# Attention scores from fp32 row groups with masked, spread queries, and a reordered program for two batches

### Which function is being tuned?

```python
# x: (16, 128, 256); ctx: (16, 128, 256). Per batch: 32 query heads, 8 key heads, D = 8, T = 128
def attention(hidden, ssm, Wq, Wk, Wv, Wsk, Wsv, Wo):      # hidden = layernorm(x), ssm = ctx
    q = heads(concat([ssm, hidden], -1) @ Wq, 32)
    kcat = concat([rep(heads(ssm @ Wsk, 8)), rep(heads(hidden @ Wk, 8))], keys)   # rep: each key head four times
    vcat = concat([rep(heads(ssm @ Wsv, 8)), rep(heads(hidden @ Wv, 8))], keys)
    scores = q @ kcat.T / sqrt(8) + slope[head] * (key_pos - query_pos)
    scores = where(causal and within 64 (ssm) or 32 (hidden) positions, scores, -inf)
    return (softmax(scores) @ vcat) @ Wo
def ffn(x, Wq, keys, e_down, e_up):                        # product keys, E = 2048, 4 heads, top 8
    q1, q2 = (x @ Wq) split in two halves of 64 per head
    s1, i1 = top_k(q1 @ keys[:, :, 0].T, 8);  s2, i2 = top_k(q2 @ keys[:, :, 1].T, 8)
    final_scores, picks = top_k(s1 + s2 over all 64 pairs, 8)
    hidden = silu(x . e_down[picks]) * relu(final_scores)
    return sum(hidden * e_up[picks])
x = x + tanh(g_xattn) * attention(layernorm(x), ctx, ...)
x = x + tanh(g_ffn) * ffn(layernorm(x), ...)
```

### Which lines change?

Masked, spread queries, repeated keys and a new order.

Nothing is placed by DMA on the chip any more, and nothing is split in three. A step `s` is one batch and one half of its key heads (four steps in all). The weights of the keys are repeated four times by VectorE (`spread_wk`), so that the projection gives each key head on 32 partitions; the queries are projected straight to 32 partitions for a key head, and VectorE multiplies them with a mask (`spread_q`) that leaves each of the four query heads its own 8 rows. Scores are then fp32 matmuls over 32 rows, in four row groups, one for each key head; mask and position bias are added by bf16 matmuls from one constant (`cb`) in both passes. The far blocks are put in the masked half of block 0's columns, so that one exponential of 128x1024 serves two key heads. Each batch and half is projected separately, the first ones first. PSUM is two sets of four banks. The matmuls of the first batch's experts stand between the last attention step's stages, the loads of the experts wait for exponentials (`exp_done` 1 and 3), and the warm-up matmuls in the middle are gone. In the cut diff, only the new order of TensorE's list is shown, down to `up_project`.

```diff
--- before.py
+++ after.py
...
+        b0_ps = ps("b0_ps", [128, 4, 512])
+        b1_ps = ps("b1_ps", [128, 4, 512])
+        q_ps = [b0_ps[:, 0, 0:256], b0_ps[:, 1, 0:256]]
+        k_ps = [b0_ps[:, 2, :], b0_ps[:, 3, :]]
+        v_ps = [b0_ps[:, 0, 256:512], b1_ps[:, 2, 0:256]]
+        xn_ps = [b1_ps[:, 0, :], b1_ps[:, 1, :]]
+        warm_ps = b1_ps[:, 3, :]
+        score_ps = [b1_ps, b0_ps, b1_ps, b1_ps]
+        v_sum_ps = [b1_ps[:, 0, :], b0_ps[:, 0, :], b1_ps[:, 0, :], b1_ps[:, 0, :]]
+        out_ps = [b1_ps[:, 1, :], b0_ps[:, 1, :], b0_ps[:, 2, :], b1_ps[:, 1, :]]
+        late_ps = [b0_ps, b1_ps]
+        o_t_ps = [s[:, 2, :] for s in late_ps]
+        wo_ps = [s[:, 3, :] for s in late_ps]
+        xn2_ps = [s[:, 0, :] for s in late_ps]
+        fq_ps = [[s[:, 1, :], s[:, 2, :]] for s in late_ps]
+        sims_ps = [[s[:, 0, :], s[:, 3, :]] for s in late_ps]
+        h_ps = [b0_ps[:, i, :] for i in (1, 3, 2, 0)]
+        coef_ps = b1_ps
+        up_ps = [b0_ps[:, 3, :], b0_ps[:, 0, :]]
...
+            load(ctx_sb[:, :, :, :], ctx_t[:, :, :, :], ctx_loaded)
             load(small[:, :], c_small[:, :], small_loaded)
-            load(wkv_sb[:, :, :, :], wkv[:, :, :, :], wkv_loaded)
             load(wq_sb[:, KC:2 * KC, :], wq[:, KC:2 * KC, :], wq_loaded[1])
-
-            def load_rows(b):
-
-                for lo, hi in ROW_CUTS:
-                    load(k_op[b][R_ALIBI + lo:R_ALIBI + hi, :, :], c_krows[lo:hi, :, :], rows_loaded[b])
-                    load(q_op[b][R_ALIBI + lo:R_ALIBI + hi, :, :, :], c_qrows[lo:hi, :, :, :], rows_loaded[b])
-
-            for b in range(B):
-                load_rows(b)
-            load(k_op[1][R_MAX:R_MAX + N_MAX, :, :], c_ones[:, :, :], max_ones_loaded)
-
-            for b in range(B):
-                place_k(sp, b, LEAD, 0, (0, 1, 2), k_lead_loaded[b])
-                place_k(sp, b, REST, R_REST, (0, 1, 2), k_rest_loaded[b])
-            load(iotas[:, :], c_iota[:, :], iota_loaded)
+            load(cb[:, :], c_bf[:, :], cb_loaded)
+            load(wv_sb[:, :, :], wv[:, :, :], wv_loaded)
             load(gates[:, :], g[:, :], gates_loaded)
             load(wo_sb[:, :, :], wo[:, :, :], wo_loaded)
             load(fwq_sb[:, :, :], fwq.rearrange("(k p) n -> p k n", p=128), fwq_loaded)
             load(keys_sb[:, :, :], keys_t[:, :, :], keys_loaded)
+            load(iotas[:, :], c_iota[:, :], iota_loaded)
+            sp.wait_ge(exp_done, 1)
             load(down_sb[:, :, :], down_t.rearrange("(k p) n -> p k n", p=128), down_loaded)
+            sp.wait_ge(exp_done, 3)
...
+            pool.wait_ge(k_far_set, 1)
             for b in range(B):
-                place_q(pool, b, REST, R_REST, (2, 1, 0), q_rest_loaded[b])
-
-            for half in range(2):
-                heads = slice(NG4 * half, NG4 * half + NG4)
-                for part in range(N_MAX):
-                    pool.wait_ge(max_split, 2 + N_MAX * half + part + 1)
-                    pool.dma_start(q_op[1][R_MAX + part:R_MAX + part + 1, heads].rearrange("r h n t -> r (h n) t"),
-                                   mt_parts[1][:, half, part, :]).then_inc(max_loaded[half], 16)
+                pool.wait_ge(k_ready, NC * (b + 1))
+                for i, n in enumerate(FAR):
+                    pool.tensor_copy(k_far[:, b, :, i, QB * i:QB * i + QB], k_rep[:, b, :, FAR[n]:FAR[n] + QB]).then_inc(k_far_set, 1)
...
+            def exps(s, pairs=range(2)):
+                b, c = divmod(s, NC)
+                for pair in pairs:
+                    if b and pair == 0:
+                        act.wait_ge(pv_done, s - NC + 1)
+                    act.wait_ge(scores_filled, s + 1)
+                    kv = NG4 * c + 2 * pair
+                    nc.scalar.activation(probs[:, kv:kv + 2, :], score_ps[s][:, 2 * pair:2 * pair + 2, :], ACT.Exp).then_inc(exp_done, 1)
...
+            def spread_q(s):
+                b, c = divmod(s, NC)
+                dve.wait_ge(q_projected, s + 1)
+                if s == 0:
+                    dve.wait_ge(small_loaded, 16)
+                q = q_ps[c][:, 128 * b:128 * b + 128].rearrange("p (n q) -> p n q", n=NBLK)
+                v.tensor_tensor(q_own[:, b, c], q.unsqueeze(2).broadcast_to([128, NBLK, NJ, QB]),
+                                own_rows.unsqueeze(1).unsqueeze(3).broadcast_to([128, NBLK, NJ, QB]), ALU.mult).then_inc(q_ready, 1)
...
+            def maxima(s):
+                dve.wait_ge(max_filled, s + 1)
+                src = score_ps[s]
+                v.tensor_reduce(m_neg[s][:, :, 0], src[:, :, 0:KB], AX_X, ALU.max, negate=True)
+                v.tensor_reduce(m_neg[s][:, :, 1], src[:, :, KB:KB + NEAR], AX_X, ALU.max, negate=True)
+                link(v.tensor_reduce(m_neg[s][:, :, 2:4], src[:, :, 192:512].rearrange("p g (n k) -> p g n k", n=2),
+                                     AX_X, ALU.max, negate=True))
+                if s == 0:
+                    dve.wait_ge(cols_set, NS)
+                cols = m_cols[s][:, :].rearrange("p (g r) -> p g r", g=NG4)
+                high = cols[:, :, R_HIGH:R_HIGH + NBLK]
+                link(v.tensor_copy(high, m_neg[s][:, :, :]))
+                v.tensor_tensor(cols[:, :, R_LOW:R_LOW + NBLK], m_neg[s][:, :, :], high, ALU.subtract).then_inc(max_split, 1)
+
+            def max_copy(s):
+                dve.wait_ge(max_turned, s + 1)
+                v.tensor_copy(m_rows[s][:, :], score_ps[s][:, 0, 0:64].bitcast(BF16)).then_inc(max_ready, 1)
...
+            def ctx_project():
+                pe.wait_ge(ctx_loaded, 16)
+                pe.wait_ge(wq_loaded[0], 16)
+                for c in range(NC):
+                    for k in range(KC):
+                        mm(q_ps[c], wq_sb[:, k, 128 * c:128 * c + 128], ctx_sb[:, :, k, :], start=(k == 0), stop=False)
+                pe.wait_ge(wk_spread, 1)
+                for c in range(NC):
+                    to = k_ps[c].rearrange("p (b n a t) -> p a b n t", b=B, a=NSRC, t=QB)[:, 0]
+                    for k in range(KC):
+                        mm(to, wk_rep[:, k, NG4 * c:NG4 * c + NG4].rearrange("p h j d -> p (h j d)"),
+                           ctx_sb[:, :, k, :].rearrange("p b (n t) -> p b n t", t=QB), start=(k == 0), stop=(k == KC - 1))
+
+            def project_q(s):
+                b, c = divmod(s, NC)
+                pe.wait_ge(xn_t_ready, b + 1)
+                if s == 0:
+                    pe.wait_ge(wq_loaded[1], 16)
+                elif b:
+
+                    pe.wait_ge(q_ready, s - 1)
...
+            def max_scores(s):
+                b, c = divmod(s, NC)
+                if s == 0:
+                    pe.wait_ge(cb_loaded, 16)
+                    pe.wait_ge(k_ready, 1)
+                    pe.wait_ge(q_ready, 1)
+                    pe.wait_ge(xn_t_ready, B)
+                elif s == 1:
+
+                    pe.wait_ge(k_ready, NS)
+                    pe.wait_ge(q_ready, NS)
+                    pe.wait_ge(v_ready, 1)
+                elif s == 2:
+                    pe.wait_ge(o_normed, 1)
+                    pe.wait_ge(v_ready, B)
+                else:
+                    pe.wait_ge(exp_done, 2 * s)
+                    pe.wait_ge(o_raw_ready, s)
+                rows = [slice(32 * g, 32 * g + 32) for g in range(NG4)]
+                for g, r in enumerate(rows):
+                    mm(score_ps[s][:, g, :], cb[r, B_EYE:B_EYE + 128], cb[r, B_MASK1:B_MASK1 + 512], start=True, stop=False)
+                for g, r in enumerate(rows):
+                    mm(score_ps[s][:, g, :], cb[r, B_SLOPE + 128 * c:B_SLOPE + 128 * c + 128], cb[r, B_KPOS1:B_KPOS1 + 512], start=False, stop=False)
+                for n, at, width, to in PIECES:
+                    for g, r in enumerate(rows):
+                        last = mm(score_ps[s][:, g, to:to + width], q_own[r, b, c, n].rearrange("p j q -> p (j q)"), k_rep[r, b, c, at:at + width],
+                                  start=False, stop=True)
                 last.then_inc(max_filled, 1)
...
+            def turn_max(s):
+                pe.wait_ge(max_split, s + 1)
+                nc.tensor.transpose(score_ps[s][:, 0, 0:64].bitcast(BF16), m_cols[s][:, :], cb[:, B_IDENT:B_IDENT + 128]).then_inc(max_turned, 1)
+
+            def scores(s):
+                b, c = divmod(s, NC)
+                if s == 0:
+                    pe.wait_ge(k_pad_set, 1)
+                if c == 0:
+                    pe.wait_ge(k_far_set, 2 * b + 3)
+                pe.wait_ge(max_ready, s + 1)
+                rows = [slice(32 * g, 32 * g + 32) for g in range(NG4)]
+                for n in (0, 2, 3, 1):
+                    for g, r in enumerate(rows):
+                        mm(score_ps[s][:, g, 128 * n:128 * n + 128], k_rep[r, b, c, KB * n:KB * n + NEAR], q_own[r, b, c, n].rearrange("p j q -> p (j q)"),
+                           start=(n == 0), stop=False)
+                for i, n in enumerate(FAR):
+                    for g, r in enumerate(rows):
```

(166 more changed lines are left out.)

627 lines of the change are left out of this document (168 added, 459 removed).

### What did one profiled run look like?

The page is one execution under the profiler, slowest core; times in us unless marked ns, Lnnn a source line. Parts: engine busy times, 40 slices in busy tenths (PEclk is TensorE's granted clock), DMA queues, the critical chain, the costliest instruction groups (busy, mean ns, idle before and its releaser), DMA issues.

```text
span 106.3 us, 3098 instructions; the slowest of 8 cores (103.5 to 106.3 us)
## 1 busy us (share of the span) xinstructions
PE 88.0 (83%) x1332; PEld 71.1 (67%) x1334; DVE 61.2 (58%) x221; ACT 31.2 (29%) x67; POOL 9.8 (9%) x20
## 2 busy tenths in 40 slices
PE   7639978400498999878989998989999999999990
PEld 2138877100365777746759897979999968888870
DVE  5700026200085895734443899999999999746001
ACT  4000132555000676226667433235342020000000
POOL 7400004620000000230020000010000000000000
PEclk9999999985557999999999999999999999999999
DMA  2999984686999999620000000000000000000101
GB/s 75 186 249 225 265 176 114 125 120 107 200 224 346 413 344 317 213 95 11 0 9 0 0 6 0 0 0 0 6 3 0 6 6 0 0 6 0 49 0 49
DMA packets 6697, 10.50 MB, mean 99 GB/s; under 512 B 942, under 2 KB 5166, under 8 KB 6294
## 3 DMA queue, kind: packets, MB, share of 16 engines
q1 hardware_dynamic: 5836, 9.50, 33.5%
q10 hardware_dynamic: 432, 0.39, 2.5%
q0 software_dynamic: 416, 0.41, 2.1%
HBM read 8.65 MB, written 0.26 MB: 84 GB/s over the span
## 4 chain that ended last, share of the span: by engine, by line
PE 57%; DMA 14%; DVE 14%; issue 7%; SPq 3%; ACT 1%; POOL 1%; DVEq 0%
PE m_ps L754 15%; PE s_ps L1017 8%; PE far_ps L1045 7%; PE o_ps L1045 7%; DMA shared<-k_parts 6%; PE s_ps L754 5%; DMA other<-mt_parts 5%; DMA ctx_sb<-ctx_t 4%; PE m_ps L978 4%; PE far_ps L811 2%; DVE top_i L601 2%; PE o_ps L811 2%; SPq L298 2%; DVE top_s L592 2%; DVE o_norm L553 1%
## 5 line engine op out<-in xcount | busy, mean ns | idle before, releaser
L1017 PE MATMUL s_ps<-xn_t,down_sb 128*128 128x128 f32 x128 | 15.7, 277 | 0.0
L1017 PEld LDWEIGHTS s_ps<-xn_t,down_sb 128*128 128x128 f32 x128 | 14.9, 192 | 0.4 <-issue 0.2
L392 ACT ACTIVATE probs<-s_ps 128x512 f32<-128x512 f32 x16 | 9.2, 596 | 5.2 <-PE s_ps L754 5.0
L754 PE MATMUL m_ps<-shared 91*128 91x128 bf16 (+3 forms) x40 | 3.8, 262 | 7.4 <-issue 7.4
L754 PEld LDWEIGHTS m_ps<-shared 91*128 91x128 bf16 x40 | 3.5, 132 | 9.3 <-issue 9.3
L433 ACT ACTIVATE hs<-s_ps 128x512 f32<-128x512 f32 x8 | 4.8, 598 | 12.6 <-PE s_ps L1017 12.6
L811 PE MATMUL far_ps<-const-bfloat16-1.0 128*128 128x512 bf16 x17 | 7.6, 585 | 0.9 <-PEq L1208 0.8
L524 DVE TENSOR_REDUCE m_neg<-m_ps 128x2 f32<-128x128 f32 x8 | 2.3, 288 | 10.5 <-PE m_ps L754 10.3
L1045 PE MATMUL far_ps<-up_sb,hs 128*128 128x256 f32 x32 | 7.6, 385 | 0.0
L1045 PE MATMUL o_ps<-up_sb,hs 128*128 128x256 f32 x32 | 7.1, 381 | 0.0
L1045 PEld LDWEIGHTS o_ps<-up_sb,hs 128*128 128x128 f32 x32 | 6.0, 190 | 1.0 <-DVE hs L687 0.2
(11 more groups left out here) (144 smaller groups left out, 166.0 us busy)
## 6 DMA issues: line engine op xcount, KB each, us to landing
down_sb<-down_t SPq DMA_DIRECT2D x1, 2048.0 KB, 15.4
up_sb<-up SPq DMA_DIRECT2D x1, 2048.0 KB, 20.6
wq_sb<-wq SPq DMA_DIRECT2D x2, 256.0 KB, 4.6
shared<-c_qrows SPq DMA_DIRECT2D x1, 512.0 KB
other<-c_qrows SPq DMA_DIRECT2D x1, 512.0 KB
fwq_sb<-fwq SPq DMA_DIRECT2D x1, 512.0 KB, 10.4
shared<-c_krows SPq DMA_DIRECT2D x1, 384.0 KB
other<-c_krows SPq DMA_DIRECT2D x1, 384.0 KB
```

Of the source, the lines that this page charges most:

```text
L392: nc.scalar.activation(probs[:, kv, :], s_ps[:, kv % 2, :], ACT.Exp).then_inc(near_exp, 1)
L754: return nc.tensor.matmul(out, lhs, rhs, start=start, stop=stop, skip_group_check=True)
L1017: last = nc.tensor.matmul(s_ps[:, c % 2, i * T:(i + 1) * T], down_sb[:, k, a * NK:(a + 1) * NK], xn2_t[b][:, k, :], start=(k == 0), stop=( ...
```

### What were the times without the change?

| what | value |
|---|---|
| median of the runs | 108.58 us |
| the runs | 108.17, 108.58, 114.6 us |
| profiled execution, its own time | 108.17 us |
| profiled span, slowest core | 106.3 us |
| spans of the eight cores | 103.5 to 106.3 us |
| TensorE matmul busy | 88.0 us (83%) |
| TensorE weight loads busy | 71.1 us (67%) |
| VectorE busy | 61.2 us (58%) |
| ScalarE busy | 31.2 us (29%) |
| GpSimd busy | 9.8 us (9%) |
| moved by DMA | 10.50 MB in 6697 packets |

### Did it help?

Slower: a run takes 2.5% more time than it did.

The changed kernel takes 1.025 times as long as the kernel before (95% interval 1.013 to 1.037): it is slower, but whether by more than 2% is not settled. Over ten runs each its median was 114.08 us (109.84 to 118.23), against 108.37 us (107.18 to 114.6) for the kernel before. Its profiled execution took 110.12 us, with a span of 108.2 us on the slowest core, against 108.17 and 106.3 us before. Runs in which a whole group of four cores was longer at a lower clock are left out of the ratios, and the profiled execution of the changed kernel is just such a one (mean granted clock 0.983 on cores 0 to 3, 0.967 on cores 4 to 7).

A forecast was written before the change was run, and what follows sets the result against it. The prediction took nearly full VectorE and TensorE after batch 0's first expert scores as the bound, a tail of about 47.5 us. With 12.5 us gained and 3 us given back, it wrote 108.6 - 12 = about 97 us, range 90 to 103.5.

The forecast's parts named there:

- the tail counted from batch 0: From batch 0's first expert scores (58.5 us) to the last addition (103.7 us): about 47.5 us to span end, hardly able to shrink.
- the last step's maxima and copies: Work of the fourth attention step falling into VectorE's full tail, claimed to cost about 3 us there.
- The sum itself: Whole kernel: 12.5 us gained, 3 us given back, small further losses or gains, written as 108.6 - 12 = about 97 us.
- 12.5 us gained: Front of the kernel up to batch 0's expert scores: reached at about 46 us instead of 58.5.
- The first pass: Start of the first scores pass: about 12 us instead of 27.9, once the constants are in, with all placing removed.
- The steps: Attention steps: 9 to 10 us each; three, with batch 0's output, queries and sub-keys, end at about 46 us.
- The row groups: Score matmuls on TensorE: about 80 a step in four row groups, at 40 to 60 ns, costing 3 to 5 us.
- The way to the slower side: Score passes: fp32 row groups don't overlap, two passes take about 10 us, ending about 111 us; chance of slower 0.06.

### Why was the prediction wrong?

**The main cause of the outcome.** The end of the changed kernel hangs on batch 1, not on batch 0, and the change left batch 1 where it was. The first scores pass began 13.2 us earlier (14.2 instead of 27.4 us on the median core), but the four attention steps now run one behind the other, and the fourth, the second half of batch 1, starts only at 51 us on the slowest core, behind batch 0's queries and sub-keys. Batch 1's second layernorm therefore reached TensorE (its transpose) at 69.6 us, against 69.0 before, and from there to the end both kernels have about the same chain. With the last step's passes, maxima and exponentials left out, batch 1's transpose came 6.5 us earlier and the kernel ended 5.0 us earlier on the median core, at 106.65 us in time. With the steps reordered so that batch 0's top-k came 4.3 us later and batch 1's transpose 0.8 us earlier, the end came 0.8 us earlier: it followed batch 1. In the changed kernel and all six variants of it the median over the cores is 34.4 to 36.6 us from batch 1's transpose to the end (34.2 in the kernel before), but 49.6 to 55.6 us from batch 0's top-k (45.3 before).

**The step that failed: the tail counted from batch 0.** The prediction took the end as a fixed 47.5 us behind the first expert scores of batch 0, plus 3 us for the last step's maxima and copies, since VectorE and TensorE were nearly full there. Measured between the medians from batch 0's top-k to the last addition: 45.3 us before, 54.3 us after. For the kernel before the reading was right. Its chain (start us, us, what) runs through VectorE without a wait from batch 0's top-k to batch 1's normalised input:

```profile
58.84 1.65 DVE top_s L592 x8
...
69.53 0.42 DVE xn L496
70.00 0.44 PE m_ps L966 x2
```

There batch 1's transpose comes 11.2 us behind batch 0's top-k on every core, because all scores of batch 1 are done by then (its last second pass ends at 54.4 us on the slowest core) and only its last product with V is left. The prediction kept this distance and did not ask what it rested on. In the changed kernel a whole step of batch 1 (two passes, maxima, exponentials, product with V) begins only when batch 0's top-k does, and the transpose comes 19.4 us behind it on every core. On the slowest cores the tail grew from 45.3 to 55.0 us: 3.2 us are more work of VectorE up to batch 1's top-k, about the 3 us that were counted; 4.4 us are VectorE waiting there, most of it 2.33 and 1.30 us for batch 1; 2.1 us came behind batch 1's top-k. VectorE is free at 75.3 us, just when batch 1's scores come (75.6 us): the lead on batch 0 is used up there. Moving batch 0's work into these waits gave a kernel at 1.011 (0.997 to 1.026) of the time before, against 1.025 (1.013 to 1.037) of the changed one; it moved the end by 0.8 us, about as much as batch 1's transpose (0.7 us). An engine that is 98% busy over 10 us does not stay what the end waits for when its work is made to come earlier.

**The sum itself.** It took 12 us off 108.6 us, but its terms, 12.5 us gained and 3 us given back, make 9.5 us, or about 99 us. This slip of 2.5 us is small beside the miss.

**The first pass: right in kind, optimistic in size.** Expected at about 12 us instead of 27.9, measured at 14.2 on the median core and 16.6 on the slowest. On the slowest core the transposes waited for the identity matrix, and the first projections then ran at a granted clock of 0.74 over 6 to 12 us:

```profile
2.11 6.72 DMA small<-c_small
```
```profile
9.79 3.12 PE L702 MATMUL b_ps<-ctx_sb,wq_sb 128*128 128x256 f32 x8
```

**The steps: right in sum, uneven.** A step (one batch, half of its key heads) was put at 9 to 10 us. From first pass to first pass they took 7.4, 10.0 and 17.0 us on the slowest core (starting at 16.6, 24.0, 34.0 and 51.0 us). The third contains what TensorE's list puts between its passes and its outputs: output projection, layernorm, queries and sub-keys of batch 0, a chain of small operations of about 0.5 us each that hands over from engine to engine. The sum of the three, 34.4 us, is just the 34 us that had been assumed from 12 to 46 us, which were to hold three steps, batch 0's output, queries and sub-keys. What the sum left out was that batch 1's last step waits behind the very same work. So batch 0's scores came 7.7 us earlier instead of 12.5, and the last step's 19.4 us to batch 1's transpose followed whole.

**The row groups: right.** The fp32 matmuls over 32 rows do overlap. In a first pass 48 records of them take 1.43 us, 30 ns each, and in a second pass 32 take 1.17 us, 37 ns each, although the mean record lasts 263 to 283 ns (start us, us, line, records):

```profile
22.11 1.17 PE L702 MATMUL b_ps<-q_own,k_rep 32*128 32x128 f32 x32
...
24.43 1.44 PE L702 MATMUL b_ps<-k_rep,q_own 32*128 32x64 f32 x48
```

Both passes of a step cost some 4 us, inside the 3 to 5 us that were put down. They were put down as about 80 matmuls at 40 to 60 ns; the list has 80, the 48 fp32 ones are recorded twice, and 4 us are 50 ns for each of the 80. "TensorEngine Tiling (Array Packing)" of the Trainium skill, under Key Properties, says that different tiles can load weights and multiply in parallel; these rows agree. The way to the slower side that the prediction named, row groups that do not overlap, was therefore not the one that came.

**Where the 13 us went.** Between the first pass and batch 1's transpose TensorE was busy 43.2 of 53.8 us in the changed kernel and 39.0 of 42.1 us before, on the slowest cores. Of the 11.7 us 4.2 us are more busy time, about as much as the 3.9 us of projections that now stand behind the first pass instead of ahead of it; the passes' higher price is offset in part by 2.6 us of warm-up matmuls that are gone and by the clock, whose mean was 0.94 in the stretch before and 1.00 after. The other 7.5 us are idle time. Before, steps of two key heads of both batches were mixed, so that scores of one stood in the waits of the other. After it, with all four key heads of a half in one step and four banks bound to it, TensorE waits for maxima (1.0 us), exponentials (1.2 us), normalised outputs (1.2 us) and copies one by one, and for 2.3 us in a pause that has no releaser in the profile. That the size of the steps is the reason for these waits is argued from the rows: no run brought the finer steps back.

**Why slower at all, and not the same.** On the median core only 1.3 us are to be explained, of which 0.6 us are there at batch 1's transpose. From there to the last addition the slowest core took 35.7 us instead of 34.2. In that stretch the granted clock was 0.50, the 1.2 GHz level, from 80.5 to 83.9 us, right behind a pause of 1.40 us in the middle of the coefficients: 48 records of expert matmuls took 7.18 us there, 150 ns each, while 56 took 6.45 us, 115 ns each, in the kernel before, which is 1.7 us for the 48. The kernel before granted full speed there on all cores. That the lower clock costs this much is borne out core by core. In the traces of the changed kernel and of three variants (VectorE's waits filled, warm-up matmuls ahead of batch 1's transpose, the experts' loads not held back) 9 of the 32 cores had a mean granted clock of 1.00 over 66 to 100 us and took 33.2 to 34.0 us from batch 1's transpose to the end; 17 had 0.95 and took 34.4 to 35.8 us; 6 had 0.90 and took 36.3 to 37.1 us. By these cores the tail at full speed would be no longer than the 34.2 us of the kernel before. Why the clock falls in the changed kernel and not before is not shown: seven warm-up matmuls ahead of the transpose did not keep it up. What is open besides is why the eight cores end further apart (101.7 to 106.1 us after, 101.3 to 104.2 us before), which counts because the slowest one decides.

### What carries over to other kernels?

When two independent pieces of work share the engines, find the later one's entry into each stage and ask of every change whether that entry moves; an earlier start of the first piece is only slack once the later one sets the end. Larger steps with serial hand-overs (pass, maxima, transpose, pass, exponential, product) need another step's work ready in TensorE's list at each hand-over: here TensorE was idle for 10.6 us with coarse steps (2.3 us of it in a pause of another kind) where it had 3.1 us with finer mixed ones. Test such a theory by leaving out the last step of the later piece, and by trading the two pieces against each other: one moves the end if it is on the path, the other tells which of the two it follows.

### What did the runs show of the hardware?

TensorE pauses at fixed places of its list, without any semaphore wait there. In the second pass of step 2 all eight cores of the changed kernel stop in the middle of a row of four equal matmuls, for 1.23 to 3.42 us, and in the coefficients of batch 0 all eight stop for 1.25 to 1.98 us although almost nothing moves by DMA then. Two of these places on one core (start us, us, line, matmuls, idle before):

```profile
31.02 0.23 PE L702 MATMUL b_ps<-cb 32*128 32x128 bf16 x3
33.57 0.37 PE L702 MATMUL b_ps<-cb 32*128 32x128 bf16 x5 [2.33 <-issue]
...
80.04 0.51 PE L702 MATMUL b_ps<-w_hots,hots 64*128 64x32 bf16 x27 [1.40 <-issue]
```

The place of the second pause is fixed by the list and not by time. The row there has 192 matmuls, and the pause comes with 27 of them left, on all eight cores, in the changed kernel and in four variants of it, two of which have TensorE's steps in another order but as many matmuls. With seven warm-up matmuls put in ahead of it, the pause came seven matmuls earlier in the row, with 34 left, again on all eight cores (core 0):

```profile
79.41 0.59 PE L702 MATMUL b_ps<-w_hots,hots 64*128 64x32 bf16 x34 [1.58 <-issue]
```

The first pause is the longer and the more uneven one, and it lies in the 2 MB load of the down weights; with the loads started earlier it stood at another place of the list, with 1.9 to 3.3 us. The page of the profile lists small transfers on a queue for instructions (12 packets, 0.20 MB); that TensorE waits for its next instructions would fit these and the shift by seven, but no run isolates it.

The clock falls after such pauses in a busy kernel too. Seven of eight cores show a granted clock below 1.00 in 72 to 84 us, and none did in the kernel before. On the slowest core the rows by stretch (length, PE, PEld, DVE, ACT, POOL; clock) show the fall behind the pause:

```profile
78.00:79.00 1.00, 0.64 (x51) 0.54 (x43) 1.00 (x8) 0.00 (x0) 0.00 (x0) 1.00 0.00 0
79.00:80.00 1.00, 0.00 (x0) 0.00 (x0) 1.00 (x9) 0.00 (x0) 0.00 (x0) 1.00 0.00 0
80.00:81.00 1.00, 0.96 (x29) 0.93 (x30) 1.00 (x12) 0.00 (x0) 0.00 (x0) 0.76 0.00 0
81.00:82.00 1.00, 1.00 (x7) 1.00 (x6) 1.00 (x7) 0.00 (x0) 0.00 (x0) 0.50 0.06 16
```

"TensorE: Matmul & The Clock Gate" of the Trainium skill, under "What's actually happening", puts it that "the default state is throttled, and activity releases the throttle"; the fall behind the pause agrees with it. Seven more matmuls of 512 columns, 8 us ahead of the pause, did not prevent it: again seven of eight cores showed 0.86 over 72 to 84 us.
